# Negation of the row maxima on GpSimd, a small exponential ahead of each attention, and small products in the second attention's fill

## What was changed

The negation leaves VectorE. GpSimd does it head by head; its own work is dealt out over the heads: heads 2 to 5 of a batch take one quarter each of the next batch's mask, and every fourth head up to head 36 takes one `iota`. In `attention_turned` (so also in the third attention) and in `attention_direct` ScalarE's list begins with an exponential of 128 x 2 elements into a new tile `warm`. In the second attention's iterations 6 to 9 (h = 0 to 3) TensorE gets a product of two identities, 128 columns, into `pO` behind the second and the fourth transposed score, eight in all. `pO` is written by the products with V from iteration 10 on.

```diff
@@ attention_turned
+            warm = self.sb("warm", [P, 2], ctx=ctx)
...
@@ gpsimd
-                        for c in range(chunks):
-                            if c in (2, 5, 9):
-                                b = (2, 5, 9).index(c) + 1
+                        for i in range(NBH):
+                            eng.wait_ge(s_x, 4 * (i + 1))
+                            need(eng, s_p, 4 * (i - 2))
+                            eng.tensor_scalar(nm[:, i % 3, :], mx[:, i % 3, :], -1.0, None, ALU.mult).then_inc(s_nm, 1)
+                            b, qt = i // H + 1, i % H - 2
+                            if b < B and 0 <= qt < ST:
                                 eng.wait_ge(self.s_raw, 16 * (b + 1))
-                                need(eng, s_x, 4 * H * (b - 1))
-                                for qt in range(ST):
-                                    eng.tensor_scalar(M[:, b % 2, qt], self.raw[:, qt], 0, 0, ALU.is_equal, ALU.is_equal).then_inc(s_bm, 1)
-                            need(eng, s_bl[c % 2], 16 * (c // 2))
-                            eng.iota(blank[:, c % 2, :, D:ROW].bitcast(I32), pattern=[[1, BLANK], [0, 1]], base=TOPK * N + c * BLANK,
-                                     channel_multiplier=L1_SLOTS // P).then_inc(s_id, 1)
+                                eng.tensor_scalar(M[:, b % 2, qt], self.raw[:, qt], 0, 0, ALU.is_equal, ALU.is_equal).then_inc(s_bm, 1)
+                            c, at = divmod(i, 4)
+                            if at == 0 and c < chunks:
+                                need(eng, s_bl[c % 2], 16 * (c // 2))
+                                eng.iota(blank[:, c % 2, :, D:ROW].bitcast(I32), pattern=[[1, BLANK], [0, 1]], base=TOPK * N + c * BLANK,
+                                         channel_multiplier=L1_SLOTS // P).then_inc(s_id, 1)
@@ vector
-                            if per_group:
-                                eng.wait_ge(s_x, 4 * (i + 1))
-                                eng.tensor_scalar(nm[:, i % 3, :], mx[:, i % 3, :], -1.0, None, ALU.mult).then_inc(s_nm, 1)
@@ scalar
+                    eng.activation(warm[:], self.ident[:, 0:2], ACT.Exp)
@@ tensor
+                            if 0 <= h < GROUP and c % 2 == 1:
+                                eng.matmul(pO[:, 0:P], self.ident[:], self.ident[:], start=True, stop=True)
```

## The computation

```python
# first: attention to ctx with an integer mask
score = einsum('bhqd,bhkd->bhqk', q, k) / sqrt(DK)
score = where(mask == 0, 1e-09, score)
attn  = softmax(score, axis=-1)
out   = einsum('bhqk,bhkd->bhqd', attn, v) ... @ Wo.T

# second: self attention, no mask
scores = einsum('bqhd,bkhd->bhqk', q, k) * scale
probs  = softmax(scores, axis=-1)

# third: attention to ctx with two biases
scores = einsum('bhtd,bhsd->bhts', q, k) * scale + attn_mask + spatial_bias + directional_bias
probs  = softmax(scores, axis=-1)
```

## Baseline

| what | us |
|---|---|
| median of 3 runs | 1737.66 |
| lowest, highest | 1731.36, 1739.45 |
| profiled execution | 1756.76 |
| its span, first to last instruction | 1755.0 |
| first block of the first attention starts (L671) | 65.6 |
| second attention starts (L875) | 422.0 |
| third attention starts (L671 again) | 937.9 |

### Its profile

One profiled execution on the slowest core, in us unless ns is written; L12 is line 12 of the kernel. 1 busy time (PEld: TensorE's weight loads), 2 busy tenths in 40 slices (PEclk: granted clock), 3 DMA queues, 4 the chain that ended last, 5 costly groups with the idle time before them and its releaser, 6 DMA issues. The chain is left out here.

```text
span 1755.0 us, 24380 instructions
## 1 busy us (share of the span) xinstructions
PE 1557.9 (89%) x8332; PEld 1035.9 (59%) x8332; DVE 1085.6 (62%) x2751; ACT 837.7 (48%) x1337; POOL 479.0 (27%) x261
## 2 busy tenths in 40 slices
PE   7899999989999996599956998889898998999992
PEld 5566666566544444399934555555663556677771
DVE  5799999655677858346566888888733530122223
ACT  3688888633566671322227777777332121211110
POOL 0201100012000000301117999999022143111111
PEclk9999999989799998899978999999979999999996
DMA  7454422025343314567656888997060012144434
GB/s 246 162 160 145 150 85 66 21 75 177 80 113 106 93 37 150 201 206 252 231 207 233 301 278 294 299 299 267 1 217 0 1 51 76 56 155 157 149 111 159
DMA packets 139208, 266.20 MB, mean 152 GB/s; under 512 B 25296, under 2 KB 69840, under 8 KB 129744
## 3 DMA queue, kind: packets, MB, share of 16 engines
q1 hardware_dynamic: 132896, 249.55, 43.5%
q0 software_dynamic: 5136, 14.06, 2.2%
q10 hardware_dynamic: 1056, 1.05, 0.2%
HBM read 206.98 MB, written 57.60 MB: 151 GB/s over the span
## 5 line engine op out<-in xcount | busy, mean ns | idle before, releaser
L683 DVE CUSTOM_DVE_ANT_0 X<-pS,M 128x512 f32<-128x512 f32 x512 | 340.5, 689 | 57.0 <-POOL M L610 40.6
L633 PE MATMUL pT<-ident,X 128*128 128x128 f32 x2048 | 305.5, 272 | 1.9 <-ACT PT L723 1.9
L624 PE MATMUL pS<-k,q 65*128 65x512 f32 (+1 forms) x512 | 254.2, 496 | 53.2 <-DVE mx L683 38.0
L610 POOL TENSOR_TENSOR M<-C,M 128x2048 f32<-128x2048 f32 x63 | 286.1, 4591 | 8.8 <-DMA M<-in_fside_Bx16xSxS 8.3
L633 PEld LDWEIGHTS pT<-ident,X 128*128 128x128 f32 x2048 | 254.2, 140 | 41.4 <-issue 4.2
L484 PE MATMUL pO<-PT,V 128*17 128x512 f32 x1536 | 203.1, 604 | 1.0 <-ACT OT L912 1.0
L624 PEld LDWEIGHTS pS<-k,q 65*128 65x128 f32 (+1 forms) x512 | 98.0, 191 | 172.8 <-DVE mx L683 107.1
L883 DVE TENSOR_REDUCE nm<-pS 128x1 fp32r<-128x512 f32 x256 | 164.9, 686 | 46.8 <-PE pS L825 37.9
L713 ACT ACTIVATE X<-X,nm 128x512 f32<-128x512 f32 x256 | 164.0, 712 | 28.7 <-DVE nm L689 28.7
L713 ACT ACTIVATE X<-X,mx 128x512 f32<-128x512 f32 x256 | 165.1, 716 | 3.9 <-DVE mx L683 3.6
L698 DVE COPY PT<-pT 128x1024 f32<-128x1024 f32 x128 | 156.1, 1220 | 6.4 <-PE pT L633 6.4
(11 more groups left out here) (309 smaller groups left out, 2160.8 us busy)
## 6 DMA issues: line engine op xcount, KB each, us to landing
M<-in_fside_Bx16xSxS SPq DMA_DIRECT2D x64, 1024.0 KB, 7.4
w<-in_L_ffn_ew SPq DMA_DIRECT2D x48, 512.0 KB, 5.8
w<-in_L_ffn_W SPq DMA_DIRECT2D x23, 1024.0 KB, 8.2
q<-q_stacks SPq DMA_DIRECT2D x192, 64.0 KB, 3.8
k<-k_stacks SPq DMA_DIRECT2D x128, 64.0 KB, 3.0
xs<-top_in SPq DMA_DIRECT2D x51, 128.5 KB, 2.1
k_stacks<-hi SPq DMA_DIRECT2D x24, 256.0 KB, 2.0
q_stacks<-hi SPq DMA_DIRECT2D x24, 256.0 KB, 2.0
```

The costliest lines, as they stand in the source:

```text
L610: eng.tensor_tensor(M[:, slot], C[:, b % 2], M[:, slot], ALU.subtract).then_inc(s_m, 1)
L624: eng.matmul(pS[:, qt % 2, :], of, by, start=True, stop=True).then_inc(s_s, 1)
L633: ins = eng.transpose(pT[:, kt, qt * P:(qt + 1) * P], X[:, t % 3, qt, kt * P:(kt + 1) * P], self.ident[:])
L683: eng.tensor_tensor_reduce(X[:, i % 3, qt, :], pS[:, qt % 2, :], M[:, slot, qt, :], 2.0 if not per_group else 1.0, HIGHEST if not per_grou ...
```

## Measured

Change in run time: -0.55%.

The changed kernel has a median of 1728.33 us over 20 executions (1725.36 to 1735.23), beside 1739.13 us over 20 of the kernel before (1731.36 to 1745.43). The ratio is 0.9945 with a 95% interval of 0.9931 to 0.996: 9.6 us less, 7 to 12 by the interval. The forecast had 15.6 us less and 1722.1; the time lies in its range, and the gain is smaller. The profiled execution took 1729.34 us against 1756.76, 27 us less, which is far more than the medians differ. So the two traces are compared stage by stage, and only in the stages that the change touches.

What follows compares the result with a forecast made beforehand. In the first attention TensorE nearly bounds three heads of four, VectorE the fourth; the second loses its clock. 6.4 (negation) + 9.2 (clock, table) = 15.6 us off 1737.66 gives 1722.1, range 1713 to 1736.

Steps and rivals of the forecast that it cites:

- VectorE's share of the negation: First attention: without the negation VectorE takes 0.61 us, not 0.81, from last custom operation to copy, 0.20 us a head.
- What the ordinary heads give back: First attention, some 45 ordinary heads: TensorE has only 0.03 us of waiting each to give back, 1.4 us in all.
- closed round: First attention: VectorE runs custom operations, negation, copy and the next head's first custom operation without a hole.
- The heads behind a finished group: First attention, 15 heads after VectorE finished a group: TensorE waits 0.39 us, so all 0.20 counts, 3.0 us.
- Heads 2 to 5: First attention: TensorE has no products with V yet, VectorE alone sets the pace, 4 x 0.20 = 0.8 us.
- the three mask heads: First attention: one head per batch whose mask is made, its negation slowed by GpSimd's mask work; 3 x 0.40 = 1.2 us.
- GpSimd's negation: First attention: 0.2 us by its size, as much again for noticing the semaphore, hidden in ScalarE's idle time; price zero.
- The slack: First attention: a negation late by up to ScalarE's 0.63 us of idle a head costs nothing; every further 0.1 us costs 6.4.
- the rival: GpSimd is late (8%): first attention's exponentials wait for its negation; 0.5% lost from 1.0 us on, up to 1794 us.
- The exponential: Second attention: the table load moves to the block's start, giving back 0.8 us; in the first and third, price zero.
- The clock: Second attention, from iteration 6: load's hole gone and eight products added, the clock stays up; 9.2 us, table's 0.8 included.
- The timed executions: Whole kernel: they lose the clock like the profiled one; rival (20%): they keep it already, 7.2 us won, 1730.5.

Runs made afterwards that it cites:

- the longer clearing: Changed kernel with GpSimd clearing 128 x 2048 ahead of each head's negation, which waits for it; first attention 27.8 us longer, one execution 1759.71 us.

## Review

### Why the prediction was right, and where it was off

**VectorE's share of the negation** was read rightly: 0.20 us predicted, 0.19 seen. **What the ordinary heads give back** was mis-sized: 1.4 us were forecast from 0.03 us of waiting, and it is nothing. The wait was laid to VectorE's delay, but the custom operation that it is for stands behind its own score product, with the negation and without. That TensorE holds these heads was right, and the runs with fewer transposes show that it does; VectorE's "closed round" had 0.09 us to spare (3.84 of 3.93). **The heads behind a finished group** gave the full 0.20 us each, 2.8 us where 3.0 were forecast. Heads 2 to 5 were given 0.8 us and gave 0.4, the first of the three mask heads (head 2) among them; the two other mask heads gave their 0.4 each. Some 0.7 us came from two heads that the prediction did not have. The sum of the step was 6.4, with 4.2 as its lower bound; it measured 4.8.

**GpSimd's negation** was sized well (0.2 us, measured 0.22), and it is hidden as forecast. The slack was wrong, 0.63 us by ScalarE's mean idle time where nearly 1 us is free, and so was the price beyond it: 1.9 us of lateness cost 28 us and not 72. The point at which the change turns slower lies further out than the rival had it; with the longer clearing it did turn. The Trainium skill (GPSIMD Engine Reference, Engine selection) sends elementwise work to VectorE; its factor of two is for two inputs, and for one input, as here, it calls GpSimd "roughly line-rate". The trace has 0.22 us on GpSimd against 0.17 on VectorE, and the step still won.

**The exponential** was given 0.8 us and is worth nothing that these runs can tell: 0.9998 alone, and 0.9933 for the changed kernel without it. In the second attention the load does move off the path, but with the products in place TensorE only waited 0.37 us for it; the 0.80 us of the forecast are what it waits without them (with the negation alone it is 0.80 again). The Trainium skill (ScalarE: Activation LUTs, What ACT_TABLE_LOAD costs) would have let it give back 2.66 us; where the exponential waits for the load alone (439.76 to 441.05, 417.59 to 418.88, 436.36 to 437.65) it follows the load's start by 1.29 us, and no drain is seen.

**The clock** stayed up as forecast, in part by luck, for two things about the step were wrong. It said that the hole of the load let the clock fall; without the hole 9 of 12 executions still have a low clock, and the one that was traced lost it in this stage. And it gave the whole gain to the products. They are enough for it (0 of 12 and 0 of 11 alone), but the negation alone gets there too (1 of 12), with the second attention unchanged and 4.6 us earlier in the trace. Why it does so stays open. The price of a fall, 9.2 us, was worked out from one trace and fits that one (8.8); the two other traces with a fall lose 4.2 and 4.5. The sum could not be had by adding the parts: 0.9933 and 0.9964 multiply to 0.9897, and the whole is 0.9945. Each part alone already leaves hardly an execution with a low clock, and what is won by that can be won only once.

**The timed executions** were taken to lose the 9 us in the kernel before, with 20% for the rival that they don't. Both are true in a share: 63 of 78 have a low clock, at 9.4 us. With that share the terms give 4.8 + 0.81 x 9.4 = 12.4 us, if all 9.4 are won. Measured were 9.6 (7 to 12); the same kernel without the exponentials had 0.9933, 11.7 us, on another chip. What is left of the difference is not settled.

### What to carry to other kernels

When one engine of a full pair is relieved, the other one's own round says what is won: here 0.20 us a head were freed, and mainly the heads in which TensorE visibly waited gave them back. A wait counts only if the operation waited for is not itself waiting for the engine that waits. A stage whose clock falls in some executions and not in others makes every edit ahead of it look better or worse by that fall; list the mean clock of each execution, test with a pause before crediting the edit, and look in a trace for the stage in which the clock fell. In this kernel eight filler products made such a stage hold its clock in every trace, whatever came before it.

### What the runs showed of the hardware that was not expected

A pause of 1.7 us on VectorE made the kernel 4 to 5 us faster (the interval just touches no change), and the executions with a low mean clock went from four in five to 1 of 12; in its trace the second attention's clock still fell to 1.2 GHz, later and for 10.0 us in place of 23.8. A stretch in which TensorE is busy 4.47 of 5.10 us was followed by the lower clock, and then by 13.7 us of TensorE without a gap before the clock was back at 2.4 GHz; one with 8.88 of 10.80 us was not. With eight products of 128 x 128 among the same work the clock stayed up in all eight traces.
